# A norm pipeline that takes its blocks in another order, and a side queue that alternates keys, values and queries

## The diff under test

Four things change.

- Norm order: blocks go through the norm pipeline as 4, 0, 1, 5, 2, 3, 6, 7. A block with queries spreads its eight down-projections two per tile, keys and values first. Pair 0's turns for blocks 0 to 3 come in the order key, value, query, at new distances, those of block 3 behind the last tile.
- Loads: of twelve small constants four are loaded ahead of the pipeline, and eight (and the router bias) after tile 10's load. Tile loads 4 and 5 wait for tiles 0 and 1. The query down-projection's weights wait for tile 2, the up-projection's weights and the rope tables come later.
- The scaling of the two down-projection weights by `ln_scale` is split into two parts (at tiles 4 and 9).
- In the side queue, a pair's projections go key, value, key, value, query, instead of eight keys, four queries and eight values.

```diff
-NCONST = 12
+NCONST, NLATE = 4, 8
+ORDER = (4, 0, 1, 5, 2, 3, 6, 7)
+TILE = [4 * ORDER[n // 4] + n % 4 for n in range(NT)]
+FIRST = [ORDER.index(b) for b in range(HEAD)]
...
+    def c_parts(s, j):
+        if ORDER[s] >= NQB:
+            return [(False, j)]
+        return [(j >= 2, 2 * (j % 2)), (j >= 2, 2 * (j % 2) + 1)]
...
         # proj(p), the same on TensorE and VectorE
-            for tb in range(NBLK):
-                yield from k_turn(p, tb)
-            for tb in range(NQB):
-                yield from q_turn(p, tb)
             for n in range(NBLK):
+                yield from k_turn(p, n)
                 yield from v_turn(p, n)
+                if n % 2:
+                    yield from q_turn(p, n // 2)
...
         # VectorE, loop over tiles
-            if it == 4:
-                e.wait_ge(sem["p_vb"], 1)
-                e.wait_ge(sem["dWD"], 32)
-                ... (both weights scaled)
+            if it in (4, 9):
+                row, w = (0, wdkv) if it == 4 else (1, wdq)
+                e.wait_ge(sem["p_vb"], row + 1)
...
-            b2, j = divmod(it - 11, 4)
-            if 0 <= b2 < HEAD:
+            for b in range(HEAD):
+                r = it - 4 * FIRST[b] - 12
+                if r == 0: k_turn(0, b)
+                elif r == 1: v_turn(0, b)
+                elif r == 2: q_turn(0, b)
...
         # ScalarE's DMA queue
-        for dst, src in ((small, ...), (g2c, g2_in), (b2c, b2_in), (idbf, ...), (upper, ...), (ones, ...), (kpad, ...),
-                         (before, ...), (tok, ...), (tokhl, ...), (iota, ...), (posi, pos_in)):
+        for dst, src in ((small, ...), (g2c, g2_in), (b2c, b2_in), (idbf, ...)):
             e.dma_start(out=dst, in_=src).then_inc(sem["dC"], 16)
         e.dma_start(out=rwb, in_=rw_in.partition_broadcast(128)).then_inc(sem["dRW"], 16)
...
-            if it == 2:
+            if it == 6:
                 ... (rope tables ctab, stab)
...
         # SyncE's DMA queue
+            elif it >= 4:
+                e.wait_ge(sem[f"dX{it - 4}"], 16)
+            n = TILE[it]
+            e.dma_start(out=xb[it % 6], in_=x_in[n * 128:(n + 1) * 128, :]).then_inc(sem[f"dX{it % 6}"], 16)
+            if it == 10:
+                ... (eight constants on dCL, router bias on dRB)
...
         # GpSimd's DMA queue
+        for n, (dst, src) in enumerate(((wdkv, wdkv_t), (wdq, wdq_t))):
+            if n:
+                e.wait_ge(sem["dX2"], 16)
+            e.dma_start(out=dst, ...).then_inc(sem[f"dWD{n}"], 16)
...
         for it in range(NT):
+            if it == 4:
+                up_weights(0)
             ...
+        up_weights(1)
```

More of the change, by code:

```diff
@@ L409, in build_program, with c_turns @@
     TURN, ROPE, AT = {}, {}, {}
-    def c_turns(b):
-        return 0 if b < 0 else 4 * (b + 1) + 4 * min(b + 1, NQB)
+    def c_turns(s):
+        return sum(8 if b < NQB else 4 for b in ORDER[:s + 1]) if s >= 0 else 0
+    def c_parts(s, j):
+        if ORDER[s] >= NQB:
+            return [(False, j)]
+        return [(j >= 2, 2 * (j % 2)), (j >= 2, 2 * (j % 2) + 1)]
     def tensor_prog(e):
@@ L717, in head, with down_bias @@
                 yield from v_turn(0, b2)
+        def down_bias(row, w):
+            for cs in range(CC):
+                for dc in range(DC):
+                    m = e.matmul(gb[row][:, cs:cs + 1], w[:, dc, cs * 128:(cs + 1) * 128], b2bf[:, dc:dc + 1],
+                                 start=(dc == 0), stop=(dc == DC - 1))
+            m.then_inc(sem["p_vb"], 1)
         nc_ = 0
@@ L732, in tensor_prog @@
             if it == 2:
-                e.wait_ge(sem["dWD"], 32)
+                e.wait_ge(sem["dWD0"], 16)
                 e.wait_ge(sem["v_b2"], 1)
[L735 to L748, removed]
+                down_bias(0, wdkv)
+            s1 = tb - 1
+            if 0 <= s1 < NBLK:
+                e.wait_ge(sem["a_ht"], 4 * (s1 + 1))
+                for isq, o in c_parts(s1, j):
+                    w = wdq if isq else wdkv
+                    if s1 <= FIRST[0]:
+                        e.wait_ge(sem["v_gw"], 2 if isq else 1)
                     if nc_ >= 4:
@@ L751, in tensor_prog @@
                     for dc in range(DC):
-                        m = e.matmul(cb[nc_ % 4], w[:, dc, j * 128:(j + 1) * 128], ht[b1 % 2][:, dc, :], start=(dc == 0), stop=(dc == DC - 1))
+                        m = e.matmul(cb[nc_ % 4], w[:, dc, o * 128:(o + 1) * 128], ht[s1 % 2][:, dc, :], start=(dc == 0), stop=(dc == DC - 1))
                     m.then_inc(sem["p_c"], 1)
                     nc_ += 1
-            b2 = tb - 2
-            if 0 <= b2 < HEAD:
[L757 to L761, removed]
-                        pass
-                elif j == 1 and b2 < NQB:
-                    for _ in q_turn(0, b2):
-                        pass
-                elif j == 2:
-                    for _ in v_turn(0, b2):
+            if it == 7:
+                e.wait_ge(sem["dWD1"], 16)
+                down_bias(1, wdq)
+            for b in range(HEAD):
+                r = it - 4 * FIRST[b] - 9
+                if r == 0:
+                    if b == 0:
+                        e.wait_ge(sem["dUA"], 48)
+                        e.wait_ge(sem["v_gw"], 2)
+                    e.wait_ge(sem["a_c"], c_turns(FIRST[b] - 1) + 4)
+                    for _ in k_turn(0, b):
+                        pass
+                elif r == 1:
+                    for _ in v_turn(0, b):
+                        pass
+                elif r == 2:
+                    e.wait_ge(sem["a_c"], c_turns(FIRST[b]))
+                    for _ in q_turn(0, b):
                         pass
@@ L773, in tensor_prog @@
         e.wait_ge(sem["g_vt"], 1)
+        e.wait_ge(sem["dCL"], 16 * NLATE)
         tensor_scores(e, 0)
@@ L1349, in vector_prog @@
         e.tensor_copy(b2bf, b2c).then_inc(sem["v_b2"], 1)
-        e.tensor_copy(tokf, tok).then_inc(*c.up(sem["v_own"]))
         for it in range(NT + 4):
-            if it == 4:
-                e.wait_ge(sem["p_vb"], 1)
[L1355 to L1361, removed]
+            if it in (4, 9):
+                row, w = (0, wdkv) if it == 4 else (1, wdq)
+                e.wait_ge(sem["p_vb"], row + 1)
+                e.tensor_copy(vb[:, row * CC:(row + 1) * CC], gb[row][:, 0:CC]).then_inc(*c.up(sem["v_own"]))
+                for dc in range(DC):
+                    m = e.tensor_scalar(w[:, dc, :], w[:, dc, :], g2c[:, dc:dc + 1], None, ALU.mult)
+                m.then_inc(sem["v_gw"], 1)
             if it < NT:
-                x = xb[it % 6]
+                x, k = xb[it % 6], TILE[it]
                 e.wait_ge(sem[f"dX{it % 6}"], 16 * (it // 6 + 1))
@@ L1369, in vector_prog @@
                 own()
-                e.bn_aggr(mv[:, it, :], bn[:, it % 2, :]).then_inc(sem["v_mv"], 1)
+                e.bn_aggr(mv[:, k, :], bn[:, it % 2, :]).then_inc(sem["v_mv"], 1)
                 e.wait_ge(sem["v_mv"], it + 1)
@@ L1375, in vector_prog @@
                     e.wait_ge(sem["v_w"], it)
[L1376 to L1394, removed]
@@ L1396, in vector_prog @@
-            b2, j = divmod(it - 11, 4)
-            if 0 <= b2 < HEAD:
-                if j == 0:
-                    for _ in k_turn(0, b2):
-                        pass
-                elif j == 1 and b2 < NQB:
-                    for _ in q_turn(0, b2):
-                        pass
-                elif j == 2:
-                    for _ in v_turn(0, b2):
-                        pass
-                rest_all()
+                e.scalar_tensor_tensor(pt[:, 0, :], x, mv[:, k, 0:1], rwb, ALU.subtract, ALU.mult, accum_out=w_pm[:, k:k + 1]).then_inc(sem["v_w"], 1)
@@ new lines, in vector_prog @@
+            for b in range(HEAD):
+                r = it - 4 * FIRST[b] - 12
+                if r == 0:
+                    for _ in k_turn(0, b):
+                        pass
+                elif r == 1:
+                    for _ in v_turn(0, b):
+                        pass
+                elif r == 2:
+                    for _ in q_turn(0, b):
+                        pass
+                    rest_all()
+                if r == 0:
+                    rest_all()
+        e.wait_ge(sem["dCL"], 16 * NLATE)
@@ new lines, in vector_prog @@
+        e.tensor_copy(tokf, tok).then_inc(*c.up(sem["v_own"]))
+        e.wait_ge(sem["a_r1"], 2)
+        e.wait_ge(sem["dRB"], 16)
+        e.wait_ge(sem["v_w"], NT)
+        e.tensor_tensor(w_all, w_pm, r1, ALU.mult).then_inc(*c.up(sem["v_own"]))
+        e.tensor_scalar(r1h, r1, 0.5, None, ALU.mult).then_inc(*c.up(sem["v_own"]))
+        own()
+        e.tensor_scalar(w_all, w_all, rbc, None, ALU.add).then_inc(sem["v_wa"], 1)
+        e.scalar_tensor_tensor(nmh, mv[:, :, 0], -1.0, r1h, ALU.mult, ALU.mult).then_inc(sem["v_nh"], 1)
@@ new lines, in vector_prog @@
+        e.wait_ge(sem["v_wa"], 1)
+        e.wait_ge(sem["a_h"], NT)
+        e.memset(statt[:, :, 6:8], 0.0).then_inc(*c.up(sem["v_own"]))
```

(66 more changed lines are left out.)

## What the kernel has to compute

```python
xn = _layernorm(x)                       # x: [4, 4096, 1024]
s = attn(xn)                             # latent attention, below
g = silu(ffn(xn))                        # routed block: 511 of 4096 tokens per batch entry
x = x + s * g

# attn(x): 16 heads of 64, down-projections of rank 512
h = layernorm(x) * ln_scale + ln_bias
c_q, c_kv = h @ w_down_q.T, h @ w_down_kv.T
q, k = rope(c_q @ w_up_q.T), rope(c_kv @ w_up_k.T)
v = c_kv @ w_up_v.T
out = softmax(q @ k.T / 8) @ v @ w_out.T + x
```

## Baseline

| what | value |
|---|---|
| time, median of 3 runs | 1439.16 us (1435.35 to 1439.5) |
| profiled execution: its own time / its span | 1437.57 us / 1435.9 us (core 1) |
| busy in the span | PE 1258.1 (88%), ACT 1196.8 (83%), DVE 850.9 (59%) |
| 0 to 30 us | PE 0.00, ACT 2.43, DVE 2.01 busy |
| 60 to 120 us | PE 60.00, ACT 50.39, DVE 49.38 busy of 60 |
| 120 to 160 us | PE 32.41, ACT 34.33, DVE 33.93 busy of 40 |
| DMA, 10 to 40 us | engines 1.07 to 1.24 busy (as a share), 183 to 229 GB/s |
| first exponential of the main loop | starts at 173.10 us |
| granted clock of TensorE | 1.00 from 0 to 120 us, 0.86 to 0.93 from 180 to 600 us, 0.98 to 1.00 from 600 to 1200 us |

### Its profile

How to read it: one execution, slowest core, us unless ns; L and a number is a source line. 1 busy time by engine, 2 the same in 40 slices (tenths; PEclk the granted TensorE clock), 3 DMA queues, 4 the chain that set the end, 5 groups by cost and what they waited for, 6 DMA issues and landing times.

```text
span 1435.9 us, 39705 instructions; the slowest of 8 cores (1419.6 to 1435.9 us)
## 1 busy us (share of the span) xinstructions
PE 1258.1 (88%) x14115; PEld 712.0 (50%) x14115; DVE 850.9 (59%) x1833; ACT 1196.8 (83%) x1313; POOL 150.9 (11%) x186
## 2 busy tenths in 40 slices
PE   0698787797888888999899999999999999978997
PEld 0354354543456444555456555655555555544553
DVE  2888468665854566756763677357555565272334
ACT  1787887887788788999999999999999998896981
POOL 2101000004332200000011010021010000110000
PEclk9999998998899999999999999999999999988998
DMA  9734521017889532221227543375364340235666
GB/s 188 200 116 131 84 53 38 27 34 149 184 214 190 96 51 48 47 42 42 67 83 112 86 59 61 83 113 84 68 88 77 60 68 13 64 119 200 201 184 231
DMA packets 145531, 145.56 MB, mean 101 GB/s; under 512 B 74315, under 2 KB 116299, under 8 KB 144864
## 3 DMA queue, kind: packets, MB, share of 16 engines
q0 software_dynamic: 78096, 51.21, 25.0%
q1 hardware_dynamic: 65040, 88.75, 20.6%
q10 hardware_dynamic: 2208, 3.06, 0.8%
HBM read 136.77 MB, written 46.79 MB: 128 GB/s over the span
## 4 chain that ended last, share of the span: by engine, by line
PE 59%; DVE 16%; issue 10%; ACT 8%; DMA 4%; ACTq 1%; DVEq 1%; SPq 0%; POOL 0%; POOLq 0%
PE PS L798 16%; PE PA L813 6%; PE PB L813 6%; ACT pt L1597 5%; PE PG L706 5%; PE PG L456 4%; PE PG L691 4%; PE PG L492 3%; PE PG L435 2%; PE PS L752 2%; DVE r_q L839 2%; PE PG L600 2%; DMA FA<-a_scr 2%; DMA FA<-rw 1%; PE PG L445 1%
## 5 line engine op out<-in xcount | busy, mean ns | idle before, releaser
L1597 ACT ACTIVATE pt<-PS 128x1024 bf16<-128x1024 f32 x1024 | 1013.5, 1027 | 147.8 <-PE PS L798 111.8
L798 PE MATMUL PS<-qt,kt 64*128 64x512 bf16 x2048 | 411.8, 397 | 47.1 <-ACT pt L1597 38.7
L813 PEld LDWEIGHTS PA<-vt,pt 128*128 128x128 bf16 x4096 | 243.8, 100 | 215.2 <-issue 85.4
L813 PE MATMUL PA<-vt,pt 128*128 128x65 bf16 x4096 | 300.0, 196 | 17.7 <-DVE oq L908 14.7
L813 PE MATMUL PB<-vt,pt 128*128 128x65 bf16 x4096 | 298.0, 196 | 0.8 <-issue 0.2
L813 PEld LDWEIGHTS PB<-vt,pt 128*128 128x128 bf16 x4096 | 199.3, 99 | 2.3 <-issue 0.5
L798 PEld LDWEIGHTS PS<-qt,kt 64*128 64x128 bf16 x2048 | 102.9, 93 | 118.8 <-issue 69.9
L839 DVE CAST r_q<-PG 128x512 bf16<-128x512 f32 x112 | 77.2, 690 | 100.0 <-PE PG L435 45.3
L435 PE MATMUL PG<-ckv,wk 128*128 128x512 bf16 x256 | 79.0, 394 | 6.3 <-DVE r_q L839 6.2
L456 PE MATMUL PG<-wv,ckv 128*128 128x128 bf16 x1024 | 81.4, 225 | 1.1 <-issue 1.1
L706 PE MATMUL PG<-FA 128*128 128x512 bf16 x256 | 77.7, 384 | 2.3 <-DVE FA L1265 2.3
(11 more groups left out here) (235 smaller groups left out, 1459.5 us busy)
## 6 DMA issues: line engine op xcount, KB each, us to landing
FA<-x SPq DMA_DIRECT2D x32, 512.0 KB, 3.9
bb<-x SPq DMA_DIRECT2D x32, 256.0 KB
sg_scr<-bb SPq DMA_DIRECT2D x32, 256.0 KB
a_scr<-bb SPq DMA_DIRECT2D x32, 256.0 KB
mt_scr<-FA SPq DMA_DIRECT2D x32, 256.0 KB
FA<-fw POOLq DMA_DIRECT2D x32, 256.0 KB, 5.4
FA<-fw POOLq DMA_DIRECT2D x8, 1024.0 KB, 12.9
FA<-sg_scr SPq DMA_DIRECT2D x16, 512.0 KB, 4.5
```

What stands on the lines that cost most here:

```text
L798: m = e.matmul(sb_[:, h * 512:(h + 1) * 512], kt[64 * h:64 * h + 64, p % 2, kc * 128:(kc + 1) * 128], qt[64 * h:64 * h + 64, p % 2, qb * 5 ...
L813: m = e.matmul((PA, PB)[h][:, c * 128:c * 128 + 65], pt[:, i % RING, h * 512 + c * 128:h * 512 + (c + 1) * 128], vt[:, p % 2, kc, h * VW:h ...
L1597: e.activation(pt[:, i % RING, :], s_bank(i), AF.Exp, scale=0.125).then_inc(sem["a_ex"], 1)
```

## Measured

The edit saved 1.5% of the run time.

| | before | after |
|---|---|---|
| time, median | 1438.89 us (1435.35 to 1439.5, 4 runs) | 1418.59 us (1414.53 to 1438.93, 4 runs) |
| ratio after / before | | 0.9853 (95% interval 0.9824 to 0.9882) |
| profiled execution: its own time / its span | 1437.57 / 1435.9 us (core 1) | 1414.53 / 1412.7 us (core 5) |
| 60 to 120 us: PE, ACT, DVE busy of 60 | 60.00, 50.39, 49.38 | 57.09, 48.49, 47.80 |
| 120 to 160 us: PE, ACT, DVE busy of 40 | 32.41, 34.33, 33.93 | 40.00, 33.11, 29.29 |

The program became about 20 us faster. In some executions the cores of one die are granted a lower clock and take longer, here the one at 1438.93 us; medians include such executions, ratios leave them out.

The account below looks back on a forecast made before the run. The prediction took the front stage as unhideable: the main loop's first exponential waits for all 32 tiles and starts at 173.10 us. Terms 9 + 4 + 3 + 1 - 2 = 15 us gave 1424 us, range 1413 to 1433.

Parts of the forecast that it names:

- block 3's ropes: Front stage: about 5.7 us of VectorE work moves behind the last tile, under the last down-projections; 3 us counted.
- The start: Front stage: fewer loads ahead bring first tile and router weights earlier, 11 us forward, 9 us remaining.
- later traffic: Front stage, 20 to 50 us: deferred loads come back and tile loads wait for them; 2 us taken off.
- The balance: Front stage: TensorE full while blocks with queries pass, VectorE not; 4 us from mixing blocks, 3 us from moved ropes.
- alternation: Front stage: taking blocks with and without queries in turn fills part of VectorE's gap; some 4 us gained.
- The main loop: From the first exponential on: 1 us gained by spreading VectorE's ropes, 2 us lost to a lower granted clock.
- the side order: Main loop: the new order of projections in the side queue spreads VectorE's ropes; 1 us gained.
- the rope's cast: Main loop: TensorE waits for it in only 4.9 us of 430, so spreading ropes was counted as 1 us.
- ScalarE's waits for scores: Main loop: 71.9 us of waiting, said to come from TensorE's own load.
- The clock: Main loop, first part: it runs at a lower granted clock; 2 us lost.
- The sum: Whole kernel: 9 + 4 + 3 + 1 - 2 = 15 us faster, giving 1424 us.

## Looking back

### Why the prediction was right on the whole, and where it was wrong

The main cause of the outcome is the shorter front stage: the first exponential of the main loop starts at 161.6 us instead of 174.9, 13.3 of the roughly 20 us. 9.0 of them come with an earlier start of the norm pipeline that is made usable: with the new loads, the split scaling and block 4 first, but the blocks with queries in a row, the first exponential came at 165.9 us. The new loads alone do not do it; with them the first exponential came at 172.4 us and the kernel was no faster (ratio 1.0024). Taking the blocks with and without queries in turn, which also puts block 3's ropes behind the last tile, adds 4.3 us. The order of the side queue, run alone, gives a ratio of 0.9958 and takes the main loop from 1220.2 to 1213.1 us, 7 us in all.

**The start (forecast: 11 us earlier, 2 lost to later traffic, 9 left).** The size came out right, in part by luck, since the reason for what is lost was another one. VectorE's first instruction moved from 25.08 to 14.73 us, its first router product from 29.65 to 17.96 us, and 9.0 us reached the end of the stage. The forecast put the loss on tiles that wait for deferred traffic; no tile load shows as a wait of VectorE over 0.6 us. What it waits for is the second bias product: the query down-projection's weights had landed by 37.5 us (issued at 12.59, 24.9 us under way), but the product with them (L731) stands behind block 4's down-projections in TensorE's order and began at 48.82 us, and at tile 9 VectorE stood still for 3.3 us until it was done:

```profile
49.87 0.16 DVE L1369 COPY vb<-PG 128x4 f32<-128x4 f32 x1 [3.28 <-PE PG L731]
```

(timeline of VectorE in the kernel after, 14 to 170 us). How much depends on what else is changed with the loads was not in the forecast at all: the same loads, with the norm order 0 to 7 and one bias product and one scaling step for both weights, stop VectorE for 11.37 us at tile 4, and the first exponential gains 2.5 us of 10. The change does two things about this stop: it puts a block without queries first, and it splits the bias product and the scaling. Which of the two is needed is not shown, since no kernel has only one of them. With the loads alone, the weights of keys and values had landed by 26.7 us and VectorE came to tile 4 at 30.5 us, so the split alone might have removed this stop.

The Trainium skill, "DMA: Bandwidth & Descriptors", section "Queues, rings and completion order", says that each DMA engine takes turns between the queues that have work for it, packet by packet. The trace fits that, though the order of single packets was not read: a constant of 32 KB on ScalarE's queue landed 12.2 us after its issue while SyncE's tiles and GpSimd's weights were under way.

```profile
FA<-wdkv_t POOLq DMA_DIRECT2D x1, 1024.0 KB, 22.7
FA<-wdq_t POOLq DMA_DIRECT2D x1, 1024.0 KB, 24.9
...
idbf<-c_idbf ACTq DMA_DIRECT2D x1, 32.0 KB, 12.2
```

(DMA issues of the kernel after, 0 to 40 us: KB, us to landing.)

**The balance (forecast: 4 us from alternation and 3 us from block 3's ropes, moved behind the last tile).** Together 7 were forecast and 4.3 measured, since the order with the queries in a row also keeps block 3's ropes before the last tiles. Which of the two terms was too large is not shown. VectorE's waits of over 0.6 us between its first instruction and the last tile grew from 8.2 us (2.81 + 1.66 + 3.69, core 1) to 15.8 us (1.53 + 0.73 + 3.28 + 6.72 + 3.51, core 5), and the largest two are waits for pair 0's turns on TensorE:

```profile
82.66 0.69 DVE L854 CAST r_q<-PG 128x512 bf16<-128x512 f32 x1 [6.72 <-PE PG L444]
133.82 0.69 DVE L854 CAST r_q<-PG 128x512 bf16<-128x512 f32 x1 [3.51 <-PE PG L444]
```

VectorE's program asks for a block's keys at a fixed distance in tiles; when TensorE has not got there yet, the next tile waits behind. With the blocks with queries in a row the first of these waits is there too (core 2):

```profile
83.38 0.69 DVE L854 CAST r_q<-PG 128x512 bf16<-128x512 f32 x1 [5.54 <-PE PG L444]
```

The second is not. So of the two the wait of 3.51 us is the one that comes with alternation; that it ate the missing 2.7 us is read from the trace and not shown, since no other distance was run.

**The main loop (forecast: 1 us gained by the side order, 2 us lost to the clock).** Wrong in size and in sign: the loop gained 7.4 us. The step that failed is the reading of one row: TensorE waited for the rope's cast in only 4.9 us of 430, so the ropes were taken to be cheap. That row names one pair of instructions. In the first 64 steps alone TensorE waited 11.0 us for instructions of VectorE of any kind (mean of the cores), and 6.2 us after the change. There VectorE also makes the routed block's selection in many small instructions, and TensorE waited for those too (4.0 + 2.1 us on core 1 before, 3.8 after). The old order put 16 ropes in these 64 steps, the new one 12, and the stretch went from 86.2 to 79.1 us; with the new order kept but the value turns made as expensive on VectorE as ropes, it took 88.4 us, with 11.4 us of such waits. ScalarE's waits for scores, which the forecast put down to TensorE's own load, moved with it: 18.5, 11.0 and 20.1 us (core 1). So VectorE's load in this stretch counts, and alternation is only one way to lower it: with all eight values first, no alternation and 9 ropes the stretch took 78.7 us.

The four ropes come back in steps 64 to 127, which cost 3.8 us more, so 3.3 of the 7.4 us come from the first 128 steps. The other 4.1 us are spread over the steps behind and are hardly above the error; what makes them is not shown.

**The clock.** The forecast had a loss in the main loop and there was none. TensorE's granted clock was at its lower level, 1.2 of 2.4 GHz, for about 19 us of steps 0 to 63 before and for about 9 us after (mean of the cores, from the clock granted in the stretch). If TensorE sets the pace throughout, half of such time is lost; by that estimate about 5 of the 7.1 us come through the clock and 2 without it. VectorE's load is not all that moves the clock. With the blocks with queries in a row, the side order was the same, VectorE put 12 ropes in the stretch and TensorE waited 5.8 us for it, yet the stretch took 84.5 us with 18 us at the lower level. In that kernel TensorE stood still near step 16 for 3.3 us in the mean of the cores, and on core 1 the clock granted from 185.80 to 192.60 us, around the end of the stop at 186.72, was 0.50. What stopped TensorE there the profile does not show.

**The sum.** 9 + 7 - 1 = 15 us were forecast and 20.3 measured. The front stage was forecast too high by 3 us (16 instead of 13.3) and the main loop too low by 8. The two errors have opposite signs, so it is partly luck that the time came so near.

### What to carry to other kernels

When an early start is blocked by loads, look at which operand is needed next. Here the deferred loads alone moved the wait to the next operand (2.5 us gained of 10); with other work ahead and the two weights' preparation split, 9.0 us arrived. In a side queue's order, put the turns that are cheap on the helper engine where that engine has other urgent work; count the helper's busy time stretch by stretch, and don't judge by one wait row of the whole loop. A block order that balances two engines shifts the distances at which they meet, so the waits at the meeting points have to be read again.

### What the runs showed of the hardware

TensorE's clock fell inside the front stage of the kernel after, which I had not expected of a stage that is nearly full. After two gaps in its work its down-projections took nearly twice as long as their like. From TensorE's timeline, core 5 (the gap and its releaser stand at the end):

```profile
55.59 6.53 PE L761 MATMUL PS<-FA 128*128 128x512 bf16 x16 [5.23 <-ACT FA L1591]
...
106.71 6.57 PE L761 MATMUL PS<-FA 128*128 128x512 bf16 x16 [2.91 <-ACT FA L1591]
```

And 16 matmuls of the same kind at full clock, from the same timeline (66.30 us has the same 3.62 us):

```profile
117.46 3.62 PE L761 MATMUL PS<-FA 128*128 128x512 bf16 x16
```

Each such stretch costs 2.9 us against its like at full clock. The windows show it as 0.87 from 40 to 60 us and 0.83 from 100 to 120 us. The first was there on all eight cores, the second on two (1 and 5). What TensorE waited for in both gaps is the copy of the transposed tile.

The kernel before has 1.00 from 100 to 120 us. Its window from 40 to 60 us prints 1.00 as well, and so does the one from 0 to 20 us, in which TensorE does nothing. That value can't be taken for the clock of its first matmuls. The eight transposes of a tile took 1.01 us up to 50.67 us and 0.61 us from 56.59 us on, and the kernel after has the same two durations:

```profile
50.67 1.01 PE L730 MATMUL PS<-idbf,FA 128*128 128x128 bf16 x8 [8.03 <-ACT FA L1556]
...
56.59 0.61 PE L730 MATMUL PS<-idbf,FA 128*128 128x128 bf16 x8
```

So in both kernels TensorE began at the lower level. The kernel before also falls once inside its front stage, later than the kernel after: its window from 140 to 160 us has 0.93. The Trainium skill, "TensorE: Matmul & The Clock Gate", part "The HAM clock gate", says that the throttled state is the default and activity releases it; these rows agree.
